# One-hots of the sorts in eight pieces, table products over 128 rows with zeros, four buffers for the last gathers

## The edit

Four things change. A one-hot of the sorts is written by eight instructions of seven edges' columns instead of one of 56, with the semaphore on the last. The counts on one partition that follow the second sort are made in twelve and four pieces. The products of the table run over all 128 rows of the array instead of 32: `hcur` grows to 128 partitions, and rows 32 to 127 of it and of the weights `wb` are set to zero ahead of the stage. `raw` becomes four buffers of a batch each, and the loop of the last stage on VectorE takes four batches a turn.

```diff
@@ -154,7 +154,8 @@
         wsplit = basis_all[:][:, 0:3 * G].rearrange("p (l g) -> p l g", l=3)
         wrest = basis_all[:][:, 3 * G:4 * G]
         whalf = basis_all[:][:, 4 * G:4 * G + G // 2].bitcast(BF16)
-        raw = arena[:, 0:U * 8 * H].rearrange("p (u r) -> p u r", u=U)
+        RAWS = 4
+        raw = arena[:, 0:RAWS * B * 8 * D].rearrange("p (s u r) -> p s u r", s=RAWS, u=B)
 
         grq = wb[:, 2 * N:2 * N + 2 * B * NP].rearrange("p (b u q) -> p b u q", b=2, u=B)
         gmsg = wb[:, 2 * N + 2 * B * NP:2 * N + 2 * B * (NP + H)].rearrange("p (b u f) -> p b u f", b=2, u=B)
@@ -200,7 +201,7 @@
         xs, hs, cur = (sb(n, [NP, NJ, D]) for n in ("xs", "hs", "cur"))
         agg = sb("agg", [NP, NJ, D])
         h64 = sb("h64", [NP, NJ, H])
-        hcur = sb("hcur", [H, NP])
+        hcur = sb("hcur", [P, NP])
         scal = sb("scal", [NP, NJ, 3])
         nvec = sb("nvec", [NP, NJ])
         st = sb("st", [NP, 12, NJ])
@@ -308,7 +309,7 @@
         var_ready, std_ready = sem("var_ready"), sem("std_ready")
         table_built = sem("table_built")
         edges_ready = sem("edges_ready")
-        gathered = [sem(f"gathered{b}") for b in range(2)]
+        gathered = [sem(f"gathered{b}") for b in range(RAWS)]
         raw_free = sem("raw_free")
         dve_loop = sem("dve_loop")
         sum_done = sem("sum_done")
@@ -586,14 +587,13 @@
                     pool.wait_ge(z_stored[h], 32 + 32 * 2 * NJ)
                 pool.wait_ge(edges_ready, 4)
                 for i in range(2 * GTURNS):
-                    b = i % 2
                     pool.wait_ge(raw_free, raw0[stage] + i + 1)
                     for u in range(B):
                         g = B * i + u
                         nc.gpsimd.indirect_dma_start(
-                            out=raw[:, b * B + u, 0:2 * SIDES * D], out_offset=None, in_=tab_z,
+                            out=raw[:, i % RAWS, u, :], out_offset=None, in_=tab_z,
                             in_offset=bass.IndirectOffsetOnAxis(ap=row2[:, g:g + 1], axis=0),
-                        ).then_inc(gathered[b], 16)
+                        ).then_inc(gathered[i % RAWS], 16)
 
             for stage in GATHERS:
                 gathers(stage)
@@ -876,7 +876,7 @@
             def build():
 
                 pe.wait_ge(loaded_z, 48)
-                wz = wbuf[0:D].rearrange("i k o -> i (k o)")[:, 0:KS ** 3 * D].rearrange("i (k o) -> i k o", o=D)
+                wz = wb[:, 0:KS ** 3 * D].rearrange("i (k o) -> i k o", o=D)
                 per = BANK // D
                 for j in range(NJ):
                     pe.wait_ge(z_in, j + 1)
@@ -889,8 +889,8 @@
                         for k0 in range(0, KS * KS, per):
                             k1 = min(k0 + per, KS * KS)
                             c = (plane % 2) * ZBANKS * BANK + k0 * D
-                            mm = pe.matmul(PS[0:NP, c:c + (k1 - k0) * D], hcur[0:D, :],
-                                           wz[0:D, plane * KS * KS + k0:plane * KS * KS + k1, :],
+                            mm = pe.matmul(PS[0:NP, c:c + (k1 - k0) * D], hcur[:, :],
+                                           wz[:, plane * KS * KS + k0:plane * KS * KS + k1, :],
                                            start=True, stop=True)
                         mm.then_inc(z_mm, 1)
 
@@ -1091,7 +1091,7 @@
             dve.sem_inc(hat_done, 2)
             dve.sem_inc(gmsg_done, 2)
             dve.sem_inc(z_dve, 1)
-            dve.sem_inc(raw_free, 2)
+            dve.sem_inc(raw_free, RAWS)
             dve.wait_ge(prep_mem, 4)
             dve.wait_ge(loaded_ids, 16 * 4)
 
@@ -1136,11 +1136,13 @@
 
             def key_onehots(n, b, h):
 
-                nk = NK[n]
-                V.tensor_tensor(khot[h % 2][:, 0:KB * nk].rearrange("p (t k) -> p t k", k=nk),
-                                keys[n][:, b * KB:(b + 1) * KB].unsqueeze(2).broadcast_to([P, KB, nk]),
-                                iota_k[:, 0:nk].unsqueeze(1).broadcast_to([P, KB, nk]),
-                                ALU.is_equal).then_inc(khot_ready, 1)
+
+                nk, step = NK[n], KB // 8
+                for t in range(0, KB, step):
+                    one = V.tensor_tensor(khot[h % 2][:, t * nk:(t + step) * nk].rearrange("p (t k) -> p t k", k=nk),
+                                          keys[n][:, b * KB + t:b * KB + t + step].unsqueeze(2).broadcast_to([P, step, nk]),
+                                          iota_k[:, 0:nk].unsqueeze(1).broadcast_to([P, step, nk]), ALU.is_equal)
+                one.then_inc(khot_ready, 1)
 
             def histograms(n):
 
@@ -1271,12 +1273,13 @@
             signal(pay2_ready)
 
 
-            half = G2 // 2
-            co = wb[0:1, 0:half * C2 // 2].bitcast(BF16).rearrange("p (g k) -> p g k", k=C2)
-            for h in range(2):
-                at = slice(h * half, (h + 1) * half)
-                TT(co, iota_c[0:1, at].unsqueeze(2).broadcast_to([1, half, C2]),
-                   cstart[0:1, :].unsqueeze(1).broadcast_to([1, half, C2]), ALU.is_ge)
+            piece = G2 // 12
+            assert piece * 12 == G2
+            co = wb[0:1, 0:piece * C2 // 2].bitcast(BF16).rearrange("p (g k) -> p g k", k=C2)
+            for h in range(12):
+                at = slice(h * piece, (h + 1) * piece)
+                TT(co, iota_c[0:1, at].unsqueeze(2).broadcast_to([1, piece, C2]),
+                   cstart[0:1, :].unsqueeze(1).broadcast_to([1, piece, C2]), ALU.is_ge)
                 link(V.tensor_reduce(arena[0:1, at], co, AX.X, ALU.add))
             cellf, cellq = arena[0:1, 0:G2], arena[0:1, G2:2 * G2]
             cellq_i = arena[0:1, 2 * G2:3 * G2].bitcast(I32)
@@ -1290,10 +1293,13 @@
             link(V.scalar_tensor_tensor(cellf, cellq, float(KS), cellf, ALU.mult, ALU.add))
             CP(cell_of[:], cellf)
 
-            bo = wb[0:1, 0:NJ * G // 2].bitcast(BF16).rearrange("p (g r) -> p g r", r=NJ)
-            TT(bo, iota_c[0:1, 0:G].unsqueeze(2).broadcast_to([1, G, NJ]),
-               start[0:1, :].unsqueeze(1).broadcast_to([1, G, NJ]), ALU.is_ge)
-            link(V.tensor_reduce(arena[0:1, 0:G], bo, AX.X, ALU.add))
+            piece = G // 4
+            bo = wb[0:1, 0:NJ * piece // 2].bitcast(BF16).rearrange("p (g r) -> p g r", r=NJ)
+            for h in range(4):
+                at = slice(h * piece, (h + 1) * piece)
+                TT(bo, iota_c[0:1, at].unsqueeze(2).broadcast_to([1, piece, NJ]),
+                   start[0:1, :].unsqueeze(1).broadcast_to([1, piece, NJ]), ALU.is_ge)
+                link(V.tensor_reduce(arena[0:1, at], bo, AX.X, ALU.add))
             TS(arena[0:1, 0:G], arena[0:1, 0:G], -1.0, ALU.add)
             CP(block_of[:], arena[0:1, 0:G])
 
@@ -1548,24 +1554,24 @@
                    PS[0:NP, 0:6 * BANK].rearrange("p (a j d) -> p a j d", a=6, j=4)[:, :, :, 0:KP1])
                 CP(hsum[:, 24, :], PS[0:NP, 6 * BANK:6 * BANK + KP1])
 
-            def grouped_step(m, at, b, landed):
-
-                us = slice(b * B, b * B + B)
+            def grouped_step(m, at, n, landed):
+
+                b = n % 2
 
                 dve.wait_ge(gmsg_done, m + 2 * GTURNS + 1)
                 V.tensor_tensor(grq[:, b], pay[:, at, 0:1].broadcast_to([P, B, NP]),
                                 iota_q[:].unsqueeze(1).broadcast_to([P, B, NP]), ALU.is_equal)
 
-                dve.wait_ge(gathered[b], landed)
-                rr = raw[:, us, 0:8 * D].rearrange("p u (c f) -> p u c f", f=D)
+                dve.wait_ge(gathered[n], landed)
+                rr = raw[:, n].rearrange("p u (c f) -> p u c f", f=D)
                 V.tensor_tensor(rr, rr, basis[:, at, :].unsqueeze(3).broadcast_to([P, B, 8, D]),
                                 ALU.mult).then_inc(dve_loop, 1)
                 dve.wait_ge(dve_loop, m + gbase[0] + 1)
                 V.tensor_reduce(gmsg[:, b, :, 0:D],
-                                raw[:, us, 0:8 * D].rearrange("p u (c f) -> p u f c", f=D), AX.X,
+                                raw[:, n].rearrange("p u (c f) -> p u f c", f=D), AX.X,
                                 ALU.add).then_inc(raw_free, 1)
 
-                dve.wait_ge(raw_free, m + 2 + raw0[("grouped", 1)] + 1)
+                dve.wait_ge(raw_free, m + RAWS + raw0[("grouped", 1)] + 1)
                 dve.sem_inc(gmsg_ready, 1)
 
             def message_hots(q):
@@ -1578,9 +1584,9 @@
 
                 s = ("grouped", 1)
                 signal(agg_copied)
-                with dve.Fori(0, GTURNS) as i:
-                    for b in range(2):
-                        grouped_step(2 * i + b, bass.ds(U * i + b * B, B), b,
+                with dve.Fori(0, 2 * GTURNS // RAWS) as i:
+                    for n in range(RAWS):
+                        grouped_step(RAWS * i + n, bass.ds(RAWS * B * i + n * B, B), n,
                                      landed0[s] + per_batch[s] * i + per_batch[s])
                 dve.wait_ge(gsum_done, 2)
 
@@ -1720,6 +1726,10 @@
                 transposed(H, sT)
```

(4 more changed lines are left out.)

## The computation

```python
def spline_conv(x, row, col, basis, idx, W, b):
    z = jnp.einsum('ni,kio->nko', x, W).reshape(N * K, Fout)      # K = 125 knots, 32 -> 32
    gathered = z[col[:, None] * K + idx]                          # 8 corners of each edge
    msg = jnp.einsum('es,eso->eo', basis, gathered)
    out = jax.ops.segment_sum(msg, row, num_segments=N)
    deg = jax.ops.segment_sum(jnp.ones_like(msg[:, 0]), row, num_segments=N)
    return out / jnp.maximum(deg, 1.0)[:, None] + b
...
h = jax.nn.elu(spline_conv(ones, row, col, basis, idx, stn1_w, stn1_b))
h = jax.nn.elu(spline_conv(h, row, col, basis, idx, stn2_w, stn2_b))
t = jax.nn.elu(h @ stn3_w + stn3_b) @ stn4_w + stn4_b
new_pseudo = jnp.clip(pseudo + t[col] - t[row], 0.0, 1.0)
basis2, idx2 = spline_basis(new_pseudo)
return spline_conv(x, row, col, basis2, idx2, conv_w, conv_b)
```

## Baseline

| what | before |
|---|---|
| median time | 5058.62 us |
| profiled execution, its time / its span | 5059.9 us / 5058.2 us |
| busy: PE, DVE, ACT, POOL | 3233.5, 3096.2, 1103.8, 2699.8 us |
| mean granted clock of TensorE over the span | 0.699 |
| table stage, about 3699 to 4430 us | clock 0.50 |
| last gathers and sums, 4450 to 5058 us | clock 0.50 |

### Its profile

One profiled execution on the slowest core, in us unless ns is written; L12 is line 12 of the kernel. 1 busy time (PEld: TensorE's weight loads), 2 busy tenths in 40 slices (PEclk: granted clock), 3 DMA queues, 4 the chain that ended last, 5 costly groups with the idle time before them and its releaser, 6 DMA issues. The chain is left out here.

```text
span 5058.2 us, 68306 instructions
## 1 busy us (share of the span) xinstructions
PE 3233.5 (64%) x15973; PEld 2113.0 (42%) x15974; DVE 3096.2 (61%) x5279; ACT 1103.8 (22%) x1869; POOL 2699.8 (53%) x2557
## 2 busy tenths in 40 slices
PE   2443392567888888666665656658759999923333
PEld 2222392556656666322221121228636666623332
DVE  7999876656666666666666656663323333366666
ACT  0000000001111111488886333320012222200000
POOL 1588878777400000267777767540067772067776
PEclk9555555769999999889998777765555555555555
DMA  3000003002222122567778979752126666523333
GB/s 153 2 4 4 3 3 50 2 2 65 70 63 63 59 63 63 127 172 184 185 185 203 234 177 217 188 122 61 36 68 193 195 195 191 185 76 91 90 92 85
DMA packets 205982, 533.62 MB, mean 105 GB/s; under 512 B 99068, under 2 KB 115327, under 8 KB 181765
## 3 DMA queue, kind: packets, MB, share of 16 engines
q1 hardware_dynamic: 116248, 428.53, 30.3%
q0 software_dynamic: 87696, 89.40, 8.6%
q10 hardware_dynamic: 1872, 13.63, 0.6%
HBM read 309.02 MB, written 222.31 MB: 105 GB/s over the span
## 5 line engine op out<-in xcount | busy, mean ns | idle before, releaser
L564 POOL DMA_INDIRECT arena<-tab_h,cdst x456 | 443.0, 971 | 896.4 <-issue 890.7
L703 PE MATMUL PS<-arena 128*125 x4032 | 655.4, 307 | 66.6 <-issue 29.8
L593 POOL DMA_INDIRECT arena<-tab_z,row x416 | 458.5, 1102 | 362.6 <-DVEq L1083 230.3
L577 POOL DMA_INDIRECT basis<-tab_t,row x416 | 401.8, 966 | 447.8 <-DMA tab_t<-t 321.4
L531 POOL DMA_INDIRECT rows_dram<-acc,early x392 | 503.2, 1284 | 194.0 <-issue 121.7
L703 PEld LDWEIGHTS PS<-arena 128*125 x4032 | 512.6, 137 | 199.9 <-issue 193.6
L553 POOL DMA_INDIRECT msgs<-arena,crow x456 | 451.6, 990 | 236.6 <-issue 132.7
L1391 DVE TENSOR_TENSOR arena<-PS,basis 128x1024 f32<-128x1024 f32 x228 | 279.2, 1225 | 389.5 <-PE PS L740 387.8
L540 POOL DMA_INDIRECT rows_cell<-wide,early x392 | 420.7, 1073 | 123.7 <-issue 123.4
L851 PE MATMUL PS<-wb 128*125 128x32 f32 x832 | 195.8, 398 | 404.4 <-DVEq L1569 404.4
L1397 DVE TENSOR_REDUCE arena<-arena 128x128 f32<-128x1024 f32 x228 | 443.4, 1945 | 7.9
(11 more groups left out here) (261 smaller groups left out, 5335.3 us busy)
## 6 DMA issues: line engine op xcount, KB each, us to landing
tab_z<-arena SPq DMA_DIRECT2D x100, 1120.0 KB
arena<-adjw SPq DMA_DIRECT2D x37, 1367.2 KB
hT<-adj SPq DMA_DIRECT2D x63, 683.6 KB
wide<-adj SPq DMA_DIRECT2D x62, 683.6 KB
adjw<-acc SPq DMA_DIRECT2D x125, 273.4 KB
wide<-adjw SPq DMA_DIRECT2D x19, 1367.2 KB
hT<-adjw SPq DMA_DIRECT2D x19, 1367.2 KB
adj<-acc SPq DMA_DIRECT2D x125, 136.7 KB
```

Source lines behind the costliest of these rows:

```text
L564: nc.gpsimd.indirect_dma_start(out=xrow[:, b % XS, u, :], out_offset=None, in_=tab_h, in_offset=bass.IndirectOffsetOnAxis(ap=cdst[:, 2 * b ...
L577: nc.gpsimd.indirect_dma_start(out=trow[:, g, :], out_offset=None, in_=tab_t, in_offset=bass.IndirectOffsetOnAxis(ap=row2[:, g:g + 1], axi ...
L593: nc.gpsimd.indirect_dma_start(out=raw[:, b * B + u, 0:2 * SIDES * D], out_offset=None, in_=tab_z, in_offset=bass.IndirectOffsetOnAxis(ap= ...
L703: mm = pe.matmul(PS[0:NP, at:at + HW], asrc[:, bass.ds(slot * (4 * LW) + l * LW, NP)], ahot[:, bass.ds(slot * (2 * HW) + n * HW, HW)], sta ...
```

## Timing with the edit

The edit saved 2.8% of the run time.

The kernel now takes 4917.6 us (median of four runs, 4913.26 to 4918.59) against 5060.6 us for the kernel before on the same chip. The ratio is 0.9721, 95% interval 0.9707 to 0.9734.

A forecast was written before the change was run, and what follows sets the result against it. The prediction took TensorE at 1.2 GHz to set the table stage's pace, with GpSimd's gathers for the offsets the next limit. It summed 5058.6 - 140 + 9 - 6 - 2 = 4920 us, 8 times in 10 between 4880 and 5020.

The forecast's parts named there:

- The main cause: Table stage: zero rows bring TensorE's clock, 0.5 before, well above that; 140 us taken as the stage's gain.
- about half of their 403 us: Table stage: the time the products were to take with the zero rows; transposes and offsets were to shrink too.
- The evidence for it: Other stretches, with products filling 64 to 128 rows, hold 0.74 to 0.99 of 2.4 GHz with TensorE less busy.
- The limit behind it: Table stage: GpSimd's gathers for the offsets end 230 us before the last gathers begin, so at most 160 us go.
- 50 us of table steps behind the last gather: Table stage: some 50 us of table steps still follow the last group of gathers for the offsets.
- its 160: Table stage: the most that could go, with 20 us of basis arithmetic and some 50 us of table steps staying.
- this allowance: Table stage: 140 us taken where at most 160 could go, for a clock not always high and two store buffers.
- The memsets: Ahead of the table stage: memsets of about 4000 columns in two partition ranges cost 9 us back.
- The sorts: Sorts: pieces end the scatter some 80 us earlier; VectorE waited 21.5 us, extra instructions cost about 15, about 6 left.
- The last stage: Last gathers: GpSimd never rests, with 1.4 us of waiting for a buffer; four buffers give about 2 us.
- The sum: Whole kernel: 5058.6 - 140 + 9 - 6 - 2 = 4920 us.

## Looking back

### Why the prediction was right in its main cause and its sum, and where steps of it missed

**The main cause: the clock of TensorE in the table stage.** The prediction said that zero rows would bring the clock of this stage well above 0.5 and that the stage would lose about 140 us. It lost 136.9 of 758.6 us. Before, in the stretch from 4046 to 4173 us, TensorE was busy 125.4 of 127 us at a granted clock of 0.50 (1.2 GHz); after, 101.7 of 127 us at 0.78, a mixture of 1.2 and 2.4 GHz. With the products put back to 32 rows, and everything else of the change kept, the clock was 0.50, the stage took 758.4 us and the whole kernel was at a ratio of 1.0011 to the kernel before. With the 128 rows and their memsets alone put into the kernel before, the ratio was 0.9767. So the 96 rows of zeros are the gain of this stage, and 2.3% of the 2.8% in all. Why rows that hold zeros raise the clock no run here shows.

The price of a product, from the timeline of the kernel after: two products of one plane at 1.2 GHz, and at 2.4 GHz (start, us).

```profile
4262.89 3.03 PE L892 MATMUL PS<-wb,hcur 128*125 128x512 f32 x4 [0.38 <-DVE hcur L1613]
...
4266.57 1.51 PE L892 MATMUL PS<-wb,hcur 128*125 128x512 f32 x4
```

At the same clock 128 rows cost what 32 rows cost (3.02 us a plane before); at the higher clock half of it. The prediction had the products take about half of their 403 us; they took 280, as the clock was high for a part of the time only. The Trainium skill, on its page "TensorE: Matmul & The Clock Gate", section "Why this matters for your kernels", says that a product over 32 rows takes the same time as one over 128; at equal clock the trace agrees, 3.03 us against 3.02. The same page, in "What's actually happening", lets the clock follow how busy TensorE has been; here TensorE was busy 99% of the time over 32 rows and stayed at 1.2 GHz, and was less busy, 80%, over 128 rows at a clock of 0.78, so busy time alone doesn't tell the level, and the measurement decides.

**The evidence for it was looser than it was put.** The prediction took stretches with products over 64 to 128 rows at 0.74 to 0.99 as a sign. With 64 rows instead of 128 the clock stayed at 0.50, and the ratio was 1.0012. The layer stretch at 0.74 mixes products over 125 rows with some over 64; that those over 64 rows help to hold the clock up was read into it. Row counts between 64 and 128 were not tried.

**The limit behind it was right in kind.** The prediction named GpSimd's gathers for the offsets and two store buffers as what comes next, and 50 us of table steps behind the last gather. The gathers run at the same pace in both kernels (from 3697.6 to 4225.0 us, 527 us from first start to last, as before); behind them the table took 72 us rather than 50 (93.5 us of GpSimd's idle time less 21 of arithmetic). With four store buffers the stage was 12 to 16 us shorter, and VectorE's waits for stores fell from 163.8 to 22.8 us while those for gathers rose from 62.8 to 171.2 us; the table then took 59 us behind the last gather (80.0 less 21). In three other kernels with 128 rows and two store buffers this tail was 67 to 68 us. So 8 to 13 of the 22 us too many go with the store buffers, and the rest is open. The copies of the last groups of nodes wait for stores, 4.28 us in this case, on VectorE's timeline of the kernel after:

```profile
4271.58 0.17 DVE L1605 TENSOR_TENSOR pay<-basis,PS 128x12 f32<-128x12 f32 x1
...
4276.03 1.56 DVE L1622 COPY arena<-PS 125x640 f32<-125x640 f32 x2 [4.28 <-DMA tab_z<-arena]
```

The prediction had taken 20 us off its 160 for a clock that is not always high and for stores with two buffers. The tail's 22 us are what this allowance covered. That the products did not halve took nothing more, since the stage's end followed the gathers.

**The memsets.** The prediction had 9 us for setting the rows to zero; the stretch from the end of `t4` to the first gather behind it grew by 10.3. On VectorE's timeline of the kernel after, ahead of the signal that starts the gathers:

```profile
3685.55 3.39 DVE L1731 MEMSET wb<- 32x4000 f32 x1 [0.89 <-DVE t L1728]
3689.02 0.16 DVE L1732 MEMSET hcur<- 32x125 f32 x1
3690.08 3.39 DVE L1731 MEMSET wb<- 64x4000 f32 x1 [0.89 <-DVE hcur L1732]
```

**The sorts.** The prediction said that pieces bring the first scatter's end 80 us forward, of which 6 count, since VectorE had waited only 21.5 us for the rows and would pay 15 for more instructions. The scatter's last transfer moved from 795.3 to 739.5 us, 56 us. VectorE came to the point where it had waited 19.9 us later (785.2 to 805.1 us), so 1.6 us were left. The term was mis-sized by 4 us: the one-hots alone grew from 157.7 to 171.2 us. With the pieces undone and the rest kept, the rows were read 1.5 us later. The lesson of this part is that 56 us ahead on GpSimd buy 1.6 us here; VectorE's own chain was only 21.5 us shorter than GpSimd's, and the pieces made it 19.9 us longer.

**The last stage was the step that failed.** The prediction said 2 us for four buffers, because the profile showed 1.4 us of waiting for a buffer and 0.3 us between transfers. The stage lost 11.7 us. With two buffers put back into the kernel after it took 608.0 us, and with four 596.1 to 602.7 in five kernels, so four buffers, together with the loop on VectorE of four batches a turn that came with them, are worth 5 to 12 us. Which of the two does it was not run. From the rows of the gathers before and after, three parts carry 13.0 us, and the end behind the last transfer took 1.3 us more:

- the named wait: 1.4 us, now none;
- idle time put down to issue: 130.9 us became 126.4. All but three of these gaps are 0.3 us. The three, of 1.9 us each, are gone in the five kernels with four buffers, and stand in all three with two. They are not waits for a buffer: they stand ahead of the second transfer of a batch (the 114th, 226th and 338th in all), and the wait for a buffer stands ahead of the first. The first scatter of the kernel after, which has no such buffers, shows gaps of 1.7 us at the same three places. The one at the 114th gather, in the kernel before (lines of VectorE and GpSimd); what it is stays open:

```profile
4606.86 1.38 POOL L593 DMA_INDIRECT arena<-tab_z,row  x1 [0.30 <-issue]
4608.49 1.22 DVE L1561 TENSOR_TENSOR arena<-arena,basis 128x1024 f32<-128x1024 f32 x1 [1.07 <-DMA arena<-tab_z,row]
...
4610.15 0.94 POOL L593 DMA_INDIRECT arena<-tab_z,row  x1 [1.92 <-issue]
```

- transfers held up beside VectorE: mean 1102 ns became 1085, 7.1 us in all. The shortest transfer takes 942 ns. Of the 134 of the kernel after that take over 1.0 us, 133 overlap an instruction of two operands on VectorE; so do about half of the short ones. The longest take about 2.0 us, as here in the kernel before:

```profile
4708.64 0.68 DVE L1556 TENSOR_TENSOR wb<-pay,iota_q 128x500 f32<-128x500 f32 x1 [0.34 <-DVE wb L1564]
4708.77 1.37 POOL L593 DMA_INDIRECT arena<-tab_z,row  x1 [0.30 <-issue]
4710.39 1.22 DVE L1561 TENSOR_TENSOR arena<-arena,basis 128x1024 f32<-128x1024 f32 x1 [1.06 <-DMA arena<-tab_z,row]
4710.44 1.99 POOL L593 DMA_INDIRECT arena<-tab_z,row  x1 [0.31 <-issue]
4711.65 1.87 DVE L1564 TENSOR_REDUCE wb<-arena 128x128 f32<-128x1024 f32 x1
4712.74 0.95 POOL L593 DMA_INDIRECT arena<-tab_z,row  x1 [0.30 <-issue]
```

There are 28 transfers of over 1.9 us in each of the three kernels with two buffers, and 16 to 22 in the five with four, where the gathers' busy time was 451.4 to 457.1 us against 458.0 to 458.5. The kernel with 22 is the one whose last stage took 602.7 us, with the sorts in whole instructions. That the loop, or the buffers, shift the transfers against VectorE's products fits this; it is argued, not shown, and why that kernel has more of them is open.

**The sum.** Terms of -140, +9, -6 and -2 gave 4920 us; measured, they were -136.9, +10.3, -1.6 and -11.7, with -2.8 us between the hat functions and `t4`, where the change does nothing. The sum came out within 3 us of the measured 4917.6 (as a change, 139 us against 143.0 on one chip), because the misses of +3, +1, +4 and -10 us, with that -2.8, partly cancel. The total is better than its terms.

### What to carry to other kernels

Where TensorE sets the pace, read the granted clock beside its busy share, and where products leave rows of the array unused, try zeros in all of them: that bought 137 us here for 10 us of memsets, though 64 rows bought nothing. Before counting a gain, ask how far behind the freed engine the next one is: 56 us on GpSimd were worth 1.6, and 245 us less of TensorE's busy time in the table stage were worth 137. A small named wait is no bound for what a change of buffers and loop can bring: 1.4 us of waiting stood in the profile, and the stage lost 11.7. An idle time put down to issue that is more than its smallest value times its count holds longer gaps, and their places tell what they are not.

### What the runs showed of the hardware

- Rows and clock. Same columns and same data, with the rows alone edited: 32 rows 0.50, 64 rows 0.50, 128 rows 0.77 to 0.80 in the stretch from 4046 to 4173 us, although all the added rows hold zeros. With four store buffers, where TensorE is busy only 70% of that stretch (88.9 of 127 us), the clock was higher still, 0.84.
- Which instructions of VectorE hold GpSimd's indirect transfers. A comparison of two tensors in SBUF holds one until it ends; a sum over one tensor doesn't. Both lasted 15.3 us here, in the kernel before:

```profile
495.80 15.35 DVE L1085 TENSOR_TENSOR wb<-iota_c,cells 1x14592 bf16<-1x14592 f32 x1
496.60 15.39 POOL L531 DMA_INDIRECT rows_dram<-acc,early  x1 [0.30 <-issue]
511.18 15.34 DVE L1280 TENSOR_REDUCE arena<-wb 1x228 f32<-1x14592 bf16 x1
512.29 0.96 POOL L531 DMA_INDIRECT rows_dram<-acc,early  x1 [0.30 <-issue]
```

The Trainium skill, on its page "SBUF — State Buffer", section "Who interferes with whom", says that an instruction of VectorE with two SBUF inputs contends with GpSimd's reads, and that `tensor_reduce` never contends; the trace agrees on both. It infers there that building the descriptors of a transfer is not held by `tensor_tensor`; the indirect transfers of this kernel are held, 15.39 us against 0.96, and the measurement decides. They are held even though the comparison runs on a single partition.
- Pieces help as far as a transfer gets in between: with the counts in twelve pieces, each comparison of 2.68 us holds one transfer to about 2.59 us, and two of 0.96 us start during the sum of 2.67 us that follows.
